# A decoder kernel on one core: the heads of the first cross-attention stage go through a block transpose on DVE, and the output product takes four matmuls instead of eight

## The diff under test

`heads` leaves its rows in another order: `blocks` writes `x_A` with its columns permuted, so that row 32k+4h+e' stands for head h and value 4k+e'. A new step on DVE, `exchange`, transposes the PSUM bank in blocks of 32 by 32 into a buffer in SBUF (`x_Y`, two of them). After it a block's rows are places, and its 32 columns are the 8 heads with 4 values each. `spread` copies from there four times instead of eight, each time with a mask (`res4`) that keeps the rows of one of four place groups, into a buffer of four matrices instead of eight. `out` is four products instead of eight, and the weights are repeated as 4 x 128 columns.

The waits change with it: `spread` waits for `exchange` where it waited for `heads`; `heads` of the next pass waits for `exchange`, where it waited for `spread`; `exchange` waits for `heads`, and for the `spread` of two passes before, whose buffer it overwrites.

```diff
-        x_BT = [c.take(8 * P).rearrange("p (s m) -> p s m", s=8) for _ in range(2)]
+        x_Y = [c.take(P) for _ in range(2)]
+        x_BT = [c.take(4 * P) for _ in range(2)]
...
                 if (n, j) > (0, 0):
-                    pe.wait_ge(x_bm.sem, x_bm[n, j] - 1)
+                    pe.wait_ge(x_tr.sem, x_tr[n, j] - 1)
                 nc.tensor.matmul(ps[:, 3, 0:P], x_A, x_QT, start=True, stop=True).then_inc(x_bt.sem, 1)
...
                 pe.wait_ge(x_bm.sem, x_bm[n, j])
-                for s in range(8):
-                    mm = nc.tensor.matmul(ps[:, 6 + g, b * P:(b + 1) * P], x_BT[j % 2][:, s, :],
-                                          W(L0X, f"Wo{n}")[:, s * P:(s + 1) * P], start=(s == 0), stop=(s == 7))
+                for e in range(4):
+                    mm = nc.tensor.matmul(ps[:, 6 + g, b * P:(b + 1) * P], x_BT[j % 2][:, e * P:(e + 1) * P],
+                                          W(L0X, f"Wo{n}")[:, e * P:(e + 1) * P], start=(e == 0), stop=(e == 3))
...
-                act.wait_ge(x_bt.sem, x_bt[n, j])
+                act.wait_ge(x_tr.sem, x_tr[n, j])
                 if (n, j) >= (0, 2):
                     act.wait_ge(x_pr.sem, x_pr[n, j] - 2)
-                src = ps[:, 3, 0:P].rearrange("p (m s) -> p m s", s=8)
-                for h in range(8):
-                    dst = x_BT[j % 2][:, :, 16 * h:16 * h + 16].rearrange("p s m -> p m s")
-                    i = nc.scalar.activation(dst, src, ACT.Copy, scale=C("head16")[:, h:h + 1])
+                src = x_Y[j % 2].rearrange("p (k h e) -> p k h e", k=4, h=8)
+                dst = x_BT[j % 2].rearrange("p (e h k m) -> p k h e m", e=4, h=8, k=4)
+                for m in range(4):
+                    i = nc.scalar.activation(dst[:, :, :, :, m], src, ACT.Copy, scale=C("res4")[:, m:m + 1])
...
-                nc.vector.tensor_tensor(x_A, ps[:, 2, 0:P], C("block16"), ALU.mult).then_inc(x_Am.sem, 1)
+                nc.vector.tensor_tensor(x_A.rearrange("p (k h e) -> p h k e", k=4, h=8),
+                                        ps[:, 2, 0:P].rearrange("p (h k e) -> p h k e", h=8, k=4),
+                                        C("block16").rearrange("p (h k e) -> p h k e", h=8, k=4),
+                                        ALU.mult).then_inc(x_Am.sem, 1)
+
+            def exchange(n, j):
+
+                dve.wait_ge(x_bt.sem, x_bt[n, j])
+                if (n, j) >= (0, 2):
+                    dve.wait_ge(x_bm.sem, x_bm[n, j] - 2)
+                nc.vector.transpose(x_Y[j % 2], ps[:, 3, 0:P]).then_inc(x_tr.sem, 1)
...
                 if i < len(X2):
                     soft(*X2[i])
+                if i:
+                    exchange(*X2[i - 1])
...
-        w = f[n].T.reshape(8, 16, P).transpose(1, 0, 2).reshape(16, 8 * P)
-        return np.concatenate([w] * 8, axis=0)
+        w = f[n].T.reshape(8, 4, 4, P).transpose(1, 0, 2, 3)
+        return np.broadcast_to(w[:, None], (4, 4, 8, 4, P)).reshape(P, 4 * P)
```

More of the change, by code:

```diff
@@ L414, in build @@
         x_bt = signal("x_heads", X2)
+        x_tr = signal("x_heads_exchanged", X2)
         x_bm = signal("x_heads_spread", X2)
```

## The program it belongs to

```python
def _mhla(xq, xk, xv, Wq, Wk, Wv, Wo, masked):
    Q = jnp.einsum('bsq,hqd->bhsd', xq, Wq)          # 8 heads of 16
    K = jnp.einsum('bsq,hqd->bhsd', xk, Wk)
    V = jnp.einsum('bsq,hqd->bhsd', xv, Wv)
    ...                                              # mask on Q
    A = jnp.einsum('bhsd,bhse->bhde', jax.nn.softmax(K / SCALE, axis=-1), V)
    Bm = jnp.einsum('bhsd,bhde->bhse', jax.nn.softmax(Q / SCALE, axis=-1), A)
    b, h, w, dd = Bm.shape
    Bm = Bm.reshape(b, w, h * dd)
    return Bm @ Wo.T

y = _ln(y + _mhla(y, y, y, Wq1, Wk1, Wv1, Wo1, masked=True), g1, b1)
y = _ln(y + _mhla(y, mem, mem, Wq2, Wk2, Wv2, Wo2, masked=False), g2, b2)
h = y @ E1.T @ D1.T
y = _ln(y + (h * jax.nn.sigmoid(h)) @ E2.T @ D2.T, g3, b3)
```

## Baseline

| what | value |
|---|---|
| median of 3 runs | 5372.64 us (5360.85 to 5373.91) |
| the profiled execution's own time | 5370.19 us |
| its span, first to last instruction | 5368.5 us |
| mean granted clock of PE | 0.891 |
| PE busy | 4475.5 us (83%) |
| DVE busy | 2686.2 us (50%) |
| ACT busy | 1951.5 us (36%) |
| POOL busy | 925.5 us (17%) |

### One profiled run, no edit

How to read it: one execution, slowest core, us unless ns; L and a number is a source line. 1 busy time by engine, 2 the same in 40 slices (tenths; PEclk the granted TensorE clock), 3 DMA queues, 4 the chain that set the end, 5 groups by cost and what they waited for, 6 DMA issues and landing times. The chain is left out here.

```text
span 5368.5 us, 64554 instructions
## 1 busy us (share of the span) xinstructions
PE 4475.5 (83%) x23944; PEld 2418.8 (45%) x23944; DVE 2686.2 (50%) x6161; ACT 1951.5 (36%) x3592; POOL 925.5 (17%) x804
## 2 busy tenths in 40 slices
PE   6887889888688788988868878898886887889888
PEld 4444444643444444463344444446334444444633
DVE  5555343743555534374355553436436555343643
ACT  4233222536323322254542332225454243222445
POOL 2121100322211110032221211002222021100322
PEclk9897889979789888997978989899897898889989
DMA  2000100000100010000010001000001000100000
GB/s 81 1 3 26 56 5 0 3 17 0 55 1 3 26 56 5 0 3 17 1 54 1 3 26 56 5 3 3 15 2 53 1 3 26 56 5 3 17 1 4
DMA packets 20904, 93.60 MB, mean 17 GB/s; under 512 B 5228, under 2 KB 14444, under 8 KB 17796
## 3 DMA queue, kind: packets, MB, share of 16 engines
q1 hardware_dynamic: 20580, 89.33, 4.4%
HBM read 87.23 MB, written 2.10 MB: 17 GB/s over the span
## 5 line engine op out<-in xcount | busy, mean ns | idle before, releaser
L217 POOL TENSOR_SCALAR rstd_e<-mean_var 128x4 f32<-128x4 f32 x120 | 27.2, 227 | 2576.4 <-DVE mean_var L183 2576.0
L2112 DVE TENSOR_TENSOR arena<-ps,arena 128x512 f32<-128x512 f32 x256 | 176.5, 691 | 465.5 <-ACT arena L2062 465.5
L2062 ACT ACTIVATE arena<-ps 128x512 f32<-128x512 f32 x288 | 172.0, 597 | 606.1 <-PE ps L2010 606.0
L1570 ACT ACTIVATE arena<-ps 77x512 f32<-77x512 f32 x384 | 196.3, 591 | 470.7 <-PE ps L1488 470.7
L2452 PE MATMUL ps<-w_even,w_odd 128*128 128x512 f32 x640 | 323.9, 653 | 26.9 <-issue 26.9
L2009 PE MATMUL ps<-xT,w_even 128*128 128x512 f32 x576 | 307.3, 616 | 4.3 <-DVE arena L2099 4.3
L2016 PE MATMUL ps<-arena,w_even 128*128 128x512 f32 x576 | 295.0, 594 | 7.0 <-DVE arena L2112 4.7
L752 PE MATMUL ps<-xT,w_even 128*128 128x512 f32 (+1 forms) x544 | 269.1, 618 | 0.4
L2010 PE MATMUL ps<-arena,w_even 128*128 128x512 f32 x512 | 264.7, 599 | 0.0
L206 DVE TENSOR_TENSOR y_tok<-ps,x_tok 128x512 f32<-128x512 f32 x72 | 49.4, 687 | 354.7 <-PE ps L690 265.6
L1748 PE MATMUL ps<-arena,w_odd 128*128 128x512 f32 x512 | 220.4, 592 | 0.0
(11 more groups left out here) (422 smaller groups left out, 9642.5 us busy)
## 6 DMA issues: line engine op xcount, KB each, us to landing
w_even<-in_w SPq DMA_DIRECT2D x4, 6916.0 KB, 19.8
w_even<-in_w SPq DMA_DIRECT2D x4, 3313.5 KB, 10.9
w_odd<-in_w SPq DMA_DIRECT2D x4, 2824.5 KB, 9.7
w_odd<-in_w SPq DMA_DIRECT2D x4, 2095.0 KB, 8.2
w_odd<-in_w SPq DMA_DIRECT2D x4, 2048.0 KB, 15.2
x_in<-in_x SPq DMA_DIRECT2D x10, 256.0 KB, 2.9
w_odd<-in_w SPq DMA_DIRECT2D x4, 577.0 KB, 3.5
w<-in_w SPq DMA_DIRECT2D x1, 2050.0 KB, 10.6
```

Of the source, the lines that this page charges most:

```text
L1570: nc.scalar.activation(m["PT"][j % 2][:, c, :], bank(2 + c)[0:KC, :], ACT.Exp, scale=scale)\
L2062: nc.scalar.activation(e_sg[i % 2], bank(i % 2), ACT.Silu).then_inc(e_silu.sem, 1)
L2112: j = nc.vector.tensor_tensor(e_h[i % 2], bank(2 + i % 2), e_sg[i % 2], ALU.mult)
```

## A guess before measuring

It took DVE, ACT and PE as close to full in ordinary passes, and PE's `out` as twice in the path of crossings. Terms summed to 6.0 us a turn, 24 in four, 25.6 with the load: 5347 us, range 5330 to 5371.

## Timing with the edit

The edit saved 0.7% of the run time.

The changed kernel takes 5337.53 us, the median of 6 runs (5334.4 to 5343.25), beside 5373.27 for the kernel before in 6 runs (5360.85 to 5381.11). The ratio is 0.993, with an interval of 0.9916 to 0.9945. A second set gave 0.991 (0.9891 to 0.993). The profiled execution took 5338.45 us, 31.7 less than that of before, and its span is 5336.7.

A forecast was written before the change was run, and what follows sets the result against it.

The forecast's parts named there:

- first `out`: First output product of a turn, ahead of `heads`: eight records at 0.21 end earlier, gaining 0.65 us a turn.
- three crossings: Passes where a group is summed and normalised: `out` stands in the path twice; 1.2 us gained each, 3.6 a turn.
- ordinary passes, first attention: Three passes a turn: the added transpose lengthens DVE's ring of waits, losing 0.25 us (0.1 to 0.7).
- ordinary passes, second attention: Six passes a turn: a ring of 3.2 us, 3.45 just behind a crossing, gaining 0.8 us a turn.
- behind the last pass, to the tanh: End of the part: shorter `out` and last `spread` gain 0.95 to 1.8 us a turn, taken as 1.2.
- DVE's ring of 3.32: First attention's ordinary pass: DVE's loop of waits through the exponential, 3.06 us plus 0.26 for the transpose.
- The ring over ACT: Second attention's ordinary pass: exponential, `soft`, transpose, four copies and query copy in a row, 3.2 us.
- the lower case: Behind the last pass: if PE's clock stays down, the hidden product takes 0.85 us more, leaving 0.95 gained.
- Load: Before the loop, once: the part's weights shrink from 4100 to 3076 columns, gaining 1.6 us, at most 2.6 by bytes.
- The rival that gave the gain back behind the part: Behind the part: slow clock adds 1 to 3 us a turn, total about 5355 to 5360; chance 0.10.
- The rival of the falling clock: Inside the part: less PE work lets its clock fall to 1.2 GHz, up to 5390 us; chance 0.07.

The follow-up runs named there:

- e4: The changed kernel with a second transpose of the same bank into a buffer nobody reads, ahead of the real one; 5339.49 us, ratio 0.9928.
- e3: The changed kernel with its four output products issued twice into the same sum, so eight again; 5370.38 us, ratio 0.998.
- e1: The kernel before with only four of the eight output products, eight copies and no transpose; 5353.16 us, ratio 0.9963.
- e7: The changed kernel with transpose and copies one pass later, tanh ahead of the last copies and its product ahead of the last transpose; 5334.52 us, ratio 0.9905.
- e10: The changed kernel with six unread 128x512 products on DVE ahead of the last sum of each turn's part; 5352.78 us, ratio 0.9935.

## Looking back

### Why the prediction came out

The forecast of 5347 us was 9.5 above the median measured, inside the range. By its own steps, in us a turn (third turn):

| term | forecast | measured |
|---|---|---|
| first `out` | 0.65 | 0.80 |
| three crossings | 3.6 | 6.48 (2.10, 1.80, 2.58) |
| ordinary passes, first attention | -0.25 | -0.29 |
| ordinary passes, second attention | 0.8 | -0.84 |
| behind the last pass, to the tanh | 1.2 | 0.54 |
| sum | 6.0 | 6.7; the part as a whole 6.4 |

*First `out`* was right in step, and 0.15 too small in size. (the earlier trace rows shows ten of its 16 records and the earlier trace rows three of another's; whole, they take 2.53 and 3.02 us.)

*First attention* was right in size and partly by luck. The transpose pushes DVE back by 0.23 where I took 0.26, and e4 put 0.20 on a second one. But the pass of 3.33 is no longer DVE's ring of 3.32: the exponential now stands behind the query copy on ACT and not behind `shift`, about 0.1 later than DVE would allow. The ring over ACT, which I had at 3.2 and for the second attention alone, sets both.

The Trainium skill gives 311 ns for a transpose of bf16 in "VectorE: DVE Perf Modes", "The three transpose paths"; the 308 ns measured here, on 32-bit floats, lie close to it, and with the next instruction's start at 0.23 the whole of it was not the cost.

*Crossings* were right in mechanism and mis-sized. In the first one all of the sum's 1.20 us of waiting went, where I had 0.86: `out` also starts 0.31 earlier against the exponential, 1.18 ahead of it instead of 0.87. `heads` came 1.00 nearer to `blocks`, as worked out. The 0.64 that I charged for a clock still down at `heads` fell due in the second crossing alone (2.67 us from `blocks` to the exponential instead of 1.98). e3 shows that all but 0.2 to 0.4 us of each gain is the products'.

*Second attention* had the wrong sign, 1.64 us a turn off. Two numbers failed. The ring is 3.33 and not 3.2: the copies step by 0.30 and not by 0.254, the rate I carried over from copies that read PSUM, which is 0.18 a pass, and transpose and hand over take 0.34 where I had 0.24, against some 0.15 saved in the other terms. And the stretched L611 costs its whole 0.64 in the pass behind a crossing (3.98), where I gave it 0.25: before, nothing on ACT waited for it in that pass, and now the transpose and the copies do. In before the pass after it paid instead (4.07), through an `out` on PE that e1 shows to be the cause; I had seen the sum of three but not who set each.

*Tail.* `out` gave the 1.15 forecast, and the copies 0.83 where I had 1.01. The hidden product took 0.85 more at 1.2 GHz, named as the lower case, and `heads` to copies grew by 0.60 (1.02 instead of 0.42), 0.24 more than the transpose and hand over that I had. Behind the tanh another 0.2 was lost.

*Load.* Of the 1.6 us 1.0 was there: the weights, now 1538 KB, land in 9.6 us instead of 10.6, and PE's first product starts at 14.80 instead of 15.77 (14.4 to 14.8 in every execution with these weights, 15.7 to 15.9 in the three with the old ones). The part of the first turn still starts only 0.1 earlier, because from 60 us up to it PE's granted clock is 0.50, 0.71 before, and the first `project`s take 2.93 us instead of 1.56.

*Total.* 23.8 us in the part against 24 forecast is errors that cancel, crossings too low, second attention and tail too high. In the profiled executions the forecast missed 6.15 us: 7.8 outside the part, less 1.5 of load and 0.2 of the part. The other 3.3 is how far the two medians lie from those executions. The 7.8 is the difference of two single executions, and before's own runs lie 20 us apart, so it can't be put down to the change. The rival that gave the gain back behind the part named the right place; here it went to the good side, and in e1 and e7 to the bad (4917.8 and 4915.1). The 1 to 3 us a turn that I put on it came from no row: one stretch alone moved by 8.6 (63.10 and 54.50).

The sum carried the part's gain to the total unchanged, and that step is not shown. By the medians the changed kernel gained 35.7 us in its first set and 48.1 in the second, more than the part's 23.8. e10, whose part is only 3.9 us shorter than before's, still ran 35.8 us faster than before in its set. Every kernel with the halved `out` was 26 to 69 us faster than before beside it, whatever its part, and the two with the whole `out` were 1 and 9 faster. So the halved `out` is what makes the program faster; how the rest of the program turns it into these totals stays open, and that the total came out near the forecast is in part luck. The rival of the falling clock did show: in the second turn the part's granted clock fell from 0.85 to 0.76 with PE's busy time down from 68.42 to 59.51 us. The second crossing and the tail paid for it; the ordinary passes, but for the 3.97 and 3.98 behind a crossing, stayed at 3.32 to 3.39. (The 63% of PE work in that rival is 61% by its own numbers, 2.0 of 3.3 us.)

### What to carry to other kernels

Ask of each pass which engine sets it, since one edit can free the passes where PE stands in the path and lengthen those where a ring of DVE and ACT does; both showed here, 6.5 us against 1.1 in a turn. Time an added step by putting it in twice and the removed work by putting it back: the square of four kernels separated what one comparison mixes. And when a gain in one part is near 0.3% of a program with a varying clock, read the part itself in the trace, in more than one execution, and time the total apart from it: the rest moved by 58 us (4867.5 to 4925.7) with its code unchanged, and what the part gained is not what the program gained.

### What was not expected of the hardware

A 128x128 block transpose of 32-bit floats from PSUM took 308 ns on DVE, and the next instruction started 0.23 us after it, where a plain 128-column operation takes 0.20. A masked copy on ACT from SBUF with four-level patterns took 494 ns by the group's mean, and 0.30 us a step in a row, against 0.254 from PSUM with a strided output. And the same 682 records of products took 53.9 to 63.1 us, by granted clocks of 0.88 to 0.69.
